# Four GNN layers in one kernel: node degrees on VectorE, a bias sum on GpSimd, and a newly planned order

## The chip, the cores and the metric

The kernel runs on all 8 NeuronCores of one Trainium2 chip (two dies of four). Each core has 16 of the 128 graphs and works alone. The metric is the device time of the slowest core in microseconds. Lower is better. All data are float32.

## What is computed

For each graph (128 nodes, `x` 128x256, `adj` 128x128) four layers follow each other, each as `x = layernorm(x + layer(x, adj))`. Cut to what matters here:

```python
# layer 0: 8 heads of 32
Xp = X @ Wp + bp;  Xc = Xp @ C;  attn = tanh(A * (Xc @ Xp.T));  out = relu(attn @ Xp)
# layer 1: H = (adj != 0), two hypergraph convolutions with a ReLU and a layernorm between
xw = x @ W.T;  Dn = 1 / (H @ w), w the first row of adj;  Be = 1 / H.sum(axis=1)
out = Dn * (H @ (Be * (H.T @ xw))) + b
# layer 2: three hops
e = leaky_relu(sj + si + ab);  transition = A * exp(e), rows normalised
H = sum over k of (Xk @ Wk[k] + bk[k]),  Xk+1 = transition @ Xk;  out = relu(H)
# layer 3
deg = sum(adj, axis=-1);  gate = sigmoid(deg * Wd + bd);  xg = x * gate
QK = sigmoid(xg @ Wqk.T + bqk);  scores = (QK @ QK.T) / 16 * adj, rows normalised
out = relu(scores @ xg @ Wl.T + bl + xg @ Wr.T)
```

## The kernel before

A core's 16 graphs are 8 pairs. Every step handles one pair (two graphs side by side, 128x512), and most steps exist eight times, once per pair. Products that need precision are split into a high and a low part (`_hi` and `_lo`) and done as three matmuls (`split_product`, L1563).

The order of work is written out. `PLAN` has, for each step, a due time per pair; each engine sorts its own steps by it (`timetable`) and issues them in that order. The times are used for nothing else: at run time an engine goes on when the semaphores a step waits for are there, and waits in place when they aren't. `BANK` names the PSUM bank of each product, and `claim` makes TensorE wait until the bank's last content has been read. `warm_up` (L1864) is a filling: one matmul of 128x512 on constants, which nobody reads; 74 of them stand in TensorE's order, 59 of these in about the first 40 us.

Steps that matter around the change:

- SyncE loads `xt` (`xt_in`, x turned, 256 KB per pair), `adj_t` (`adjT`, adj turned, 128 KB per pair), `x` and four blocks of weights `w0` to `w3` (384, 1028, 1027, 769 KB), `v1` and `v3` as broadcasts of 384 KB, and `v`, two rows with `bp`, `bk` and `ab`.
- `xp` (TensorE) is the first product of layer 0, with `wp_hi` and `wp_lo`; `xpT_turned`, `xcT`, `scores0_0` and `scores0_1` (L1630), the masks (VectorE), `tanh_0` and `tanh_1` (ScalarE), `headsT` (L1782), `heads` and `res0` follow.
- `inc`, `edge_n`, `edge_0`, `edge_1`, `inc_b` (VectorE, `edge_0` on GpSimd) prepare `prop` (L1928), which is layer 1's matrix; beside it `prop` has, per graph, a matmul of `adjT` by a column of ones (L1931): the degrees of layer 3.
- `shift_0` (VectorE) and `x_next_0` (ScalarE) end layer 0, `pxT` (L1654) is layer 1's first product. The rest of layers 1 to 3 of different pairs is interleaved.
- Once only: `once_w2_sum` (L1713) and `once_beta_turned` (L1722), each four products of a broadcast column by 128x256; `once_u` (L1680 to L1685), columns for layer 2; `once_bp` and `once_bk` (L1704), which broadcast one row over the partitions by a matmul with a row of ones.

Of the kernel before, what the change touches and what calls it, by code (L numbers as in the profile page):

```python
# [34 lines left out]
W0, W1, W2, W3 = NC * D + NC * P, NC * HID + NK * D + 2 * NK, 4 * NC * D + 3 * NC, NC * D + 2 * NC * D + NC  # L35
VROW = 3 * D + 2
# [91 lines left out]
    "once_w2_sum": [1305],
    "once_beta_w2": [1325],
    "gate_arg": [1379, 1630, 9163, 10436, 14076, 16607, 19546, 21130],  # L130
    "gate": [1469, 9097, 10314, 13996, 16267, 19089, 20982, 23021],
    "xcT": [1479, 2756, 4230, 6507, 8924, 11809, 13953, 16423],
    "once_w2_f": [1498],
    "xcT_read": [1569, 2864, 4325, 6597, 9015, 12011, 14049, 16542],
    "once_w2_hi": [1642],
    "scores0_0": [1647, 2994, 4614, 6738, 9698, 12107, 14211, 16772],
    "scores0_1": [1712, 3059, 4679, 6831, 9792, 12173, 14277, 16881],
    "once_wk0_hi": [1737],
    "once_w2_lo": [1751],
    "once_u": [1781],  # L140
    "once_wk12_hi": [1791],
    "mask_0": [1864, 3148, 4749, 6901, 9862, 12271, 14349, 16951],
    "once_bk": [1879],
    "once_wk12_lo": [1904],
    "mask_1": [1924, 3395, 4809, 6961, 9931, 12330, 14408, 17070],
# [1862 lines left out]
```

## Time and profile before

| | |
|---|---|
| runs | 272.27, 272.27, 272.51 us (median 272.27) |
| profiled execution | 272.56 us in time, 270.4 us of span on the slowest core (core 1) |
| spans of the cores | 269.0 to 270.4 us |
| busy, core 1 | PE 256.9 us (95%), DVE 230.8 (85%), ACT 160.2 (59%), POOL 97.5 (36%) |
| chain that ended last | PE 64%, DVE 17%, issue 10%, ACT 4%, POOL 4% |

PE is TensorE's matmuls, PEld its weight loads, DVE VectorE, ACT ScalarE, POOL GpSimd, SPq SyncE's queue of DMAs. A PE that is busy includes the fillings; consecutive matmuls overlap, so the distance from start to start tells more than the duration of one. The granted clock is 1.00 at 2.4 GHz and 0.50 at 1.2 GHz.

### The profile page before, as it was taken

Reading aid. Unit: us, or ns where it says so; the run is one execution under the profiler, and the core shown is the slowest. Engines: PE = TensorE matmul, PEld = TensorE weight load, DVE = VectorE, ACT = ScalarE, POOL = GpSimd, SP = SyncE. Lnnn points to the kernel's source line nnn. Section 1 sums busy time; section 2 is a strip of 40 time slices with the busy share of each in tenths; the row PEclk is TensorE's granted clock in tenths of the full one; section 3 lists DMA queues with packets and bytes.
Section 4 is the critical chain, followed back from the end, with each engine's and each line's share of the span. In section 5 each row is a group of like instructions: output and inputs, shape, how many; then the busy total and the mean of one; then the engine's idle time right before and its main releaser. Section 6 shows DMA issues by size and latency. Waiting matters only on the chain.

```text
span 270.4 us, 5675 instructions; the slowest of 8 cores (269.0 to 270.4 us)
## 1 busy us (share of the span) xinstructions
PE 256.9 (95%) x1984; PEld 221.2 (82%) x1984; DVE 230.8 (85%) x665; ACT 160.2 (59%) x327; POOL 97.5 (36%) x134
## 2 busy tenths in 40 slices
PE   6999999999999999999999999999999999989960
PEld 5897899898997998789878978988888898867740
DVE  2459288999988989998999999979999999989853
ACT  2345564747477656656677955767456747654541
POOL 3204136232332150355432304470355336451441
PEclk9999599999999999999999999999999999999996
DMA  6995213010100010001102001000000100101111
GB/s 154 302 317 144 78 42 105 15 39 2 40 4 0 2 39 2 1 5 38 41 0 78 4 0 41 0 2 1 4 0 0 41 0 4 39 2 39 41 39 39
DMA packets 7552, 11.78 MB, mean 44 GB/s; under 512 B 610, under 2 KB 5730, under 8 KB 7268
## 3 DMA queue, kind: packets, MB, share of 16 engines
q1 hardware_dynamic: 7524, 11.42, 14.0%
q8 instruction: 16, 0.26, 0.4%
q14 instruction: 12, 0.10, 0.1%
HBM read 9.32 MB, written 2.10 MB: 42 GB/s over the span
## 4 chain that ended last, share of the span: by engine, by line
PE 64%; DVE 17%; issue 10%; ACT 4%; POOL 4%; POOLq 0%; ACTq 0%; DVEq 0%
PE psum L1563 33%; PE psum L1864 6%; PE psum L1575 3%; PE psum L1916 2%; PE psum L1654 2%; PE psum L1782 2%; PE psum L1630 2%; PE psum L1755 2%; PE psum L1622 2%; PE psum L1615 2%; PE psum L1928 1%; DVE stats L1004 1%; DVE hop L1474 1%; DVE hid_stats L1205 1%; DVE zT_lo L999 1%
## 5 line engine op out<-in xcount | busy, mean ns | idle before, releaser
L564 POOL TENSOR_TENSOR rstd<-var_eps,minus_half 128x2 f32<-128x2 f32 x32 | 22.5, 706 | 31.1 <-DVE var_eps L1030 30.5
L1864 PE MATMUL psum<-ones_r 128*128 128x512 f32 x74 | 23.1, 448 | 2.0 <-DVE ones_r L1433 2.0
L1563 PE MATMUL psum<-wk_hi,xT_hi 128*128 128x512 f32 (+1 forms) x64 | 23.3, 364 | 0.0
L695 ACT ACTIVATE x<-res,shift,rstd 128x256 f32<-128x256 f32 x32 | 17.5, 595 | 7.4 <-DVE shift L1036 7.3
L1022 DVE TENSOR_TENSOR att<-psum,adjT 128x512 f32<-128x512 f32 x32 | 20.4, 680 | 1.6 <-PE psum L1630 1.5
L1563 PE MATMUL psum<-wk_hi,xT_lo 128*128 128x512 f32 (+1 forms) x64 | 21.7, 338 | 0.0
L1563 PE MATMUL psum<-wk_lo,xT_hi 128*128 128x512 f32 (+1 forms) x64 | 21.6, 338 | 0.0
L1864 PEld LDWEIGHTS psum<-ones_r 128*128 128x128 f32 x74 | 14.9, 216 | 5.2 <-DVE ones_r L1433 2.0
L1563 PE MATMUL psum<-w_hi,zT_hi 128*128 128x256 f32 x64 | 18.7, 292 | 0.0
L1563 PE MATMUL psum<-w_hi,zT_lo 128*128 128x256 f32 x64 | 18.0, 282 | 0.0
L1563 PE MATMUL psum<-w_lo,zT_hi 128*128 128x256 f32 x64 | 18.0, 282 | 0.0
L695 ACT ACTIVATE wts<-wts,shift,rstd 128x256 f32<-128x256 f32 x24 | 13.1, 598 | 6.7 <-DVE shift L1036 6.5
L613 POOL TENSOR_TENSOR xT_lo<-xt_in,xT_hi 128x512 fp32r<-128x512 f32 x8 | 10.3, 1286 | 18.6 <-ACT xT_hi L690 18.6
L572 POOL TENSOR_TENSOR y<-y,bk_bc 128x512 f32<-128x512 f32 x8 | 9.6, 1195 | 15.1 <-ACT y L971 15.1
L577 POOL TENSOR_SCALAR early<-early 128x512 f32<-128x512 f32 x8 | 5.0, 630 | 27.5 <-ACT early L869 27.5
L1563 PE MATMUL psum<-w_hi,pxT_hi 128*128 128x512 f32 x32 | 13.8, 432 | 0.0
L1563 PE MATMUL psum<-wlr_hi,xg_hi 128*128 128x512 f32 x32 | 13.5, 422 | 0.0
L1563 PEld LDWEIGHTS psum<-wk_hi,xT_hi 128*128 128x128 f32 x64 | 12.0, 188 | 1.7 <-DVE zT_lo L999 0.2
L1563 PEld LDWEIGHTS psum<-wk_hi,xT_lo 128*128 128x128 f32 x64 | 12.1, 188 | 1.4
L1563 PEld LDWEIGHTS psum<-wk_lo,xT_hi 128*128 128x128 f32 x64 | 12.1, 189 | 1.1
L646 POOL TENSOR_TENSOR wts<-wts,vec 128x512 f32<-128x512 f32 x8 | 10.5, 1317 | 6.4 <-ACT wts L944 6.4
L869 ACT ACTIVATE early<-psum,hbqk 128x256 f32<-128x256 f32 x16 | 6.7, 469 | 10.3 <-PE psum L1563 10.3
(206 smaller groups left out, 886.3 us busy)
## 6 DMA issues: line engine op xcount, KB each, us to landing
xt_in<-in_xt SPq DMA_DIRECT2D x8, 256.0 KB, 3.4
x<-in_x SPq DMA_DIRECT2D x8, 256.0 KB, 2.7
out<-wts SPq DMA_DIRECT2D x8, 256.0 KB, 2.1
wts<-in_w SPq DMA_DIRECT2D x1, 1028.0 KB, 10.4
wts<-in_w SPq DMA_DIRECT2D x1, 1027.0 KB, 13.3
adjT<-in_adj_t SPq DMA_DIRECT2D x8, 128.0 KB, 5.3
wts<-in_w SPq DMA_DIRECT2D x1, 769.0 KB, 13.8
vec<-in_v SPq DMA_DIRECT2D x2, 384.0 KB, 13.1
```

Source lines behind the costliest of these rows:

```text
L564: pool.tensor_tensor(rstd[k][:, :], var_eps[k][:, :], minus_half[:, :], ALU.pow) \
L572: pool.tensor_tensor(y0[:, :, 0:D], y0[:, :, 0:D], rows(bk_bc), ALU.add).then_inc(sem("y0_bias"), 1)
L613: pool.tensor_tensor(xT0_lo[p % 2][:, :, :, :], xt_in[p % 2][:, :, :, :], value(xT0_hi[p % 2][:, :, :, :]), ALU.subtract).then_inc(sem("xT ...
L646: pool.tensor_tensor(rz3[:, :, 0:D], rz3[:, :, 0:D], rows(bl_bc), ALU.add).then_inc(sem("r_bias"), 1)
L695: act.activation(dst[:, g, :], res[k][:, g, :], ACT.Identity, scale=rstd[k][:, g:g + 1], bias=shift[k][:, g:g + 1]).then_inc(sem(f"x{k + 1 ...
L869: last = act.activation(qk[:, c, :, :].rearrange("p g n -> p (g n)"), ps("qkT", p)[:, c * G * P:(c + 1) * G * P], ACT.Tanh, scale=0.25, bi ...
L1022: dve.tensor_tensor(att[p % 2][:, q, :, :, :], ps(f"att_{q}", p).rearrange("p (g c n) -> p g c n", g=G, c=NC), adjT[p][:, :, :].unsqueeze( ...
L1563: last = pe.matmul(dst, a, r, start=b == 0 and j == 0, stop=b == len(lhs) - 1 and j == 2)
L1575: last = pe.transpose(ps(name, p)[:, at:at + P], src[:, g, c * P:(c + 1) * P], ident[:, :])
L1615: last = pe.transpose(ps(f"zT_{g}", p)[:, k * P:(k + 1) * P], hid_relu[:, g, k * P:(k + 1) * P], ident[:, :])
L1622: pe.matmul(ps(f"hop1_{g}", p)[:, 0:D + 1], alpha[:, g, :], y12[:, g, D:2 * D + 1], start=True, stop=True).then_inc(sem(f"hop1_{g}"), 1)
L1864: pe.matmul(ps("warm_up", p), ones_r[:, :], ones_r[:, :].unsqueeze(1).to_broadcast([P, 4, P]), start=True, stop=True)
```

## The change

The degrees of layer 3 no longer come from TensorE. A second load brings `adj` in its natural layout (`adjN`, two buffers, 128 KB per pair) and VectorE sums its rows (`deg`, a `tensor_reduce`); `gate_arg` reads `deg` instead of `prop`. `prop` has two matmuls fewer per pair and `prop_read` is 2 columns narrower. `bk` comes as a broadcast load of 384 KB (`v2`), issued last of the first loads, and GpSimd adds its three parts; TensorE's `once_bk` and ScalarE's `once_bk_read` are gone. `ab` travels with `w2` and is added by VectorE in `once_e_const`; `once_u` has one matmul fewer. Some semaphores are merged. All orders (`PLAN`) and banks (`BANK`) are new, and `warm_up` stands 57 times in place of 74, of which 41 come before the due time of the first `pxT` (59 before).

```diff
+            def once_v_2_step(n, p):
+                sp.dma_start(vec2[:, :], v2.partition_broadcast(P)).then_inc(sem("v_2"), 16)
+
+            def adjN_loaded_step(n, p):
+                wait(sp, "deg", p - 1)
+                wait(sp, f"adjN{p % 2}_loaded", p // 2, 16)
+                sp.dma_start(adjN[p % 2][:, :, :], pair_at(adj, p * (G * P * P))).then_inc(sem(f"adjN{p % 2}_loaded"), 16)
...
+            def once_bk_step(n, p):
+                pool.wait_ge(sem("v_2"), 16)
+                pool.tensor_tensor(bk_bc[:, :], vec2[:, 0:D], vec2[:, D:2 * D], ALU.add).then_inc(sem("bk_bc"), 1)
+                pool.wait_ge(sem("bk_bc"), 1)
+                pool.tensor_tensor(bk_bc[:, :], bk_bc[:, :], vec2[:, 2 * D:3 * D], ALU.add).then_inc(sem("bk_bc"), 1)
...
+            def deg_step(n, p):
+                wait(dve, f"adjN{p % 2}_loaded", p // 2 + 1, 16)
+                wait(dve, "gate_arg", p - 1)
+                dve.tensor_reduce(deg[p % 2][:, :], adjN[p % 2][:, :, :], AX.X, ALU.add).then_inc(sem("deg"), 1)
...
-                wait(dve, "prop_read", n)
+                wait(dve, "deg", n)
                 wait(dve, "gate", p)
...
-                                                    scalar=prop[p][:, G * (P + 1) + g:G * (P + 1) + g + 1],
+                                                    scalar=deg[p % 2][:, g:g + 1],
...
-                    if co == 0:
-                        pe.matmul(ps("u", 0)[:, 2 * NC:2 * NC + 2], ones[32:33, :], vrow[32:33, 3 * D:3 * D + 2],
-                                  start=False, stop=False)
...
-                for k in range(3):
-                    last = pe.matmul(ps("bk", 0)[:, 0:D], ones[32:33, :], vrow[32:33, k * D:(k + 1) * D],
-                                     start=k == 0, stop=k == 2)
...
-                    pe.matmul(ps("prop", p)[:, g * (P + 1):(g + 1) * (P + 1)], inc[:, g, :], inc_b[:, g, :],
-                              start=True, stop=True)
-                    at = G * (P + 1) + g
-                    last = pe.matmul(ps("prop", p)[:, at:at + 1], adjT[p][:, g, :], ones[:, 0:1], start=True, stop=True)
+                    last = pe.matmul(ps("prop", p)[:, g * (P + 1):(g + 1) * (P + 1)], inc[:, g, :], inc_b[:, g, :],
+                                     start=True, stop=True)
```

The orders at the front, by the due times, until `pxT` of pair 0 (a number after a step is its pair, xN a row of fillings):

```
TensorE before: x12, prop 0, x3, bp, x3, xp 0, x9, xpT 0, x5, prop 1, x1, beta_turned, w2_sum, xcT 0, x4,
  scores0_0 0, x3, scores0_1 0, u, bk, xp 1, x5, headsT 0, x4, xp 2, heads 0, xpT 1, prop 2, x6, xcT 1, x4,
  xp 3, scores 1, pxT 0
TensorE after:  x16, bp, x3, prop 0, xp 0, xp 1, prop 1, w2_sum, xpT 0, x9, xcT 0, x4, scores0_0 0,
  scores0_1 0, u, beta_turned, x6, headsT 0, xp 2, heads 0, xpT 1, xp 3, prop 2, xcT 1, x3, scores 1, pxT 0
SyncE before: adj 0, xt 0, w_0, v, xt 1, adj 1, w_1, v_3, w_2, x0 0, xt 2, adj 2, adj 3, w_3, v_1, xt 3
SyncE after:  xt 0, xt 1, adj 0, adj 1, v_0, w_0, w_1, adjN 0, adjN 1, v_3, w_2, adj 2, xt 2, w_3, xt 3,
  x0 0, v_1, adj 3, v_2, adjN 2, adjN 3
VectorE after, from the first mask: mask_0, mask_1, u_col, e_const, mask_2, mask_3, beta_w2, wqk_lo, edge_1 2,
  inc_b 2, wk0_lo, wlr_lo, xp_read 1, res0 0, stats 0, xpT_lo 1, aggregate_0, var_0, deg_inv 2, inc 3,
  edge_n 3, deg 2, deg 3, edge_1 3, shift_0 0
```

## Rows read from the trace of the kernel before

**Rows 1.** The cores: span and mean granted clock of TensorE.

```profile
core 1: 270.4 us, clock 0.978
...
core 5: 269.0 us, clock 0.981
```

**Rows 2.** Core 1 by stage: us, busy PE, PEld, DVE, ACT, POOL, clock, DMA, GB/s.

```profile
25.00:30.00 5.00, 5.00 (x22) 4.24 (x22) 3.89 (x9) 2.90 (x5) 3.23 (x3) 0.63 0.33 94
30.00:35.00 5.00, 5.00 (x45) 3.60 (x45) 1.20 (x5) 1.72 (x4) 0.00 (x0) 0.68 0.11 30
...
160.00:200.00 40.00, 39.97 (x333) 35.16 (x332) 37.57 (x103) 24.92 (x53) 15.57 (x21) 1.00 0.03 8
200.00:230.00 30.00, 29.73 (x191) 26.50 (x190) 28.29 (x89) 19.32 (x45) 14.46 (x18) 1.00 0.03 10
```

**Rows 3.** PxT's matmuls (L1654) on core 1, then on core 5.

```profile
L1654 PE MATMUL psum<-prop,x x64: 270/275/377, 43.4 to 206.5; 128*128 128x128 f32 x64
...
L1654 PE MATMUL psum<-prop,x x64: 270/275/377, 41.9 to 205.0; 128*128 128x128 f32 x64
```

**Rows 4.** TensorE in order of time on core 1: start, us, line, what.

```profile
9.78 0.28 PE L1563 MATMUL psum<-wp_hi,xT_hi 128*128 128x256 f32 x1
...
11.20 2.26 PE L1864 MATMUL psum<-ones_r 128*128 128x512 f32 x9
...
16.02 1.89 PE L1722 MATMUL psum<-wts 128*128 128x256 f32 x8
...
17.74 1.89 PE L1713 MATMUL psum<-wts,gamma_m 128*128 128x256 f32 x8
...
19.28 0.47 PE L1563 MATMUL psum<-xpT_hi,c_hi 128*128 128x256 f32 x1
...
23.39 0.61 PE L1680 MATMUL psum<-wts 128*128 128x2 f32 x4
...
25.21 1.85 PE L1704 MATMUL psum<-att,ones 1*128 1x256 f32 x6
...
27.00 0.58 PE L1563 MATMUL psum<-wp_hi,xT_hi 128*128 128x256 f32 x1
...
29.72 2.33 PE L1864 MATMUL psum<-ones_r 128*128 128x512 f32 x5
...
31.99 1.63 PE L1782 MATMUL psum<-att,xp 128*32 128x128 f32 x32
...
43.41 1.16 PE L1654 MATMUL psum<-prop,x 128*128 128x128 f32 x8
```

**Rows 5.** Other engines and the weights' load on core 1, in order of time.

```profile
3.78 0.42 SPq L532 DMA_DIRECT2D wts<-in_w  x1
...
6.83 0.63 ACT L772 ACTIVATE wp_hi<-wts 128x512 fp32r<-128x512 f32 x1 [0.88 <-DMA wts<-in_w]
...
9.00 0.29 DVE L1505 TENSOR_SCALAR inc<-adjT 128x256 f32<-128x256 f32 x1 [0.32 <-DMA adjT<-in_adj_t]
...
14.42 1.05 ACT L840 ACTIVATE w_hi<-wts 128x1024 fp32r<-128x1024 f32 x1
...
wts<-in_w SPq DMA_DIRECT2D x1, 1028.0 KB, 10.4
```

**Rows 6.** TensorE in prop of a middle pair, in order of time.

```profile
46.14 0.28 PE L1931 MATMUL psum<-ones,adjT 128*128 128x1 f32 x2
46.28 0.47 PE L1928 MATMUL psum<-inc_b,inc 128*128 128x129 f32 x2
```

**Rows 7.** VectorE's groups by form: busy us, mean ns, idle before.

```profile
L1140 DVE TENSOR_REDUCE edge_n<-inc 128x2 f32<-128x256 f32 x8 | 3.3, 416 | 0.2
...
L1344 DVE SCALAR_TENSOR_TENSOR early<-wts,gamma_h,psum 128x256 f32<-128x256 f32 x4 | 1.7, 474 | 0.2 <-PE psum L1713 0.2
```

**Rows 8.** VectorE and GpSimd side by side, in order of time.

```profile
26.30 1.43 DVE L1505 TENSOR_SCALAR inc<-adjT 128x256 f32<-128x256 f32 x1
...
26.32 1.25 POOL L613 TENSOR_TENSOR xT_lo<-xt_in,xT_hi 128x512 fp32r<-128x512 f32 x1
```

More of the change, by code:

```diff
@@ L128 @@
[L128 to L145, printed above, removed]
-    "once_bk_read": [1964],
[3 rows of a table removed]
-    "once_u_col": [2102],
-    "tanh_1": [2114, 3592, 5133, 7285, 10218, 12600, 14598, 17260],
-    "once_wk0_lo": [2197],
-    "headsT": [2234, 3742, 5295, 7405, 10344, 12810, 14718, 18233],
@@ new lines @@
+    "once_v_3": [504],
+    "once_w_2": [552],
+    "edge_w": [626, 1068, 2028, 3445, 3769, 4617, 5375, 6324],
+    "inc": [632, 1003, 2035, 3168, 3680, 4669, 5251, 5782],
+    "once_w_3": [721],
+    "once_bp": [730],
+    "once_bp_read": [771],
+    "edge_n": [773, 1035, 2066, 3200, 3807, 4788, 5283, 6398],
+    "x0_loaded": [817, 2929, 4445, 6117, 8226, 10949, 13425, 15690],
+    "edge_0": [822, 1084, 2430, 3249, 3856, 4838, 5332, 6447],
+    "once_wp_hi": [846],
+    "edge_1": [848, 1120, 2496, 3299, 3982, 4890, 5544, 6472],
@@ new lines @@
+    "once_gamma_h": [1305],
+    "once_w1_lo": [1318],
+    "once_w2_sum": [1350],
+    "xpT_turned": [1524, 2839, 4312, 6005, 8817, 10973, 13619, 15485],
+    "once_w2_f": [1543],
+    "xpT_hi": [1587, 2902, 4375, 6156, 8880, 11177, 13789, 15560],
+    "xpT_lo": [1699, 2995, 4438, 6265, 8943, 11336, 14095, 15775],
+    "once_w2_hi": [1711],
+    "gate_arg": [1759, 1950, 9302, 10596, 14366, 16477, 19610, 21229],
+    "xcT": [1790, 3079, 4522, 6958, 9452, 11683, 14208, 16071],
+    "xpT_read": [1806, 3120, 4525, 6336, 9078, 11436, 14420, 15958],
@@ new lines @@
+    "headsT": [2530, 4031, 5734, 7743, 10549, 13066, 15167, 18376],
+    "once_wk0_lo": [2556],
+    "once_wlr_lo": [2630],
+    "headsT_read": [2679, 4152, 5856, 7937, 10674, 13188, 15288, 18526],
+    "once_b2_half": [2757],
+    "heads": [2796, 4268, 5932, 8069, 10786, 13292, 15528, 18640],
+    "res0": [2859, 4375, 6046, 8155, 10878, 13355, 15619, 18770],
+    "layer_stats_0": [2930, 4704, 6180, 8226, 10950, 13429, 15691, 18842],
+    "once_bk": [3037],
[5 rows of a table added]
+    "pxT": [3445, 5090, 6713, 8861, 12055, 13804, 16462, 19219],
@@ L301 @@
-    "xcT": [5, 4, 6, 1, 5, 1, 3, 5],
-    "xgT": [7, 3, 7, 1, 5, 2, 1, 7],
-    "xp": [7, 1, 6, 7, 3, 2, 4, 0],
-    "xpT": [6, 7, 0, 7, 3, 2, 7, 0],
[8 rows of a table removed]
[4 rows of a table added]
+    "beta_turned": [1],
+    "bp": [7],
+    "conv": [6, 1, 6, 4, 0, 1, 4, 2],
+    "gram": [4, 2, 6, 1, 1, 1, 6, 1],
+    "heads": [1, 5, 3, 3, 0, 1, 1, 6],
+    "headsT": [1, 5, 3, 3, 2, 1, 2, 6],
[7 rows of a table added]
+    "prop": [7, 6, 1, 2, 3, 6, 2, 6],
+    "pxT": [5, 3, 3, 0, 1, 2, 2, 5],
+    "qkT": [1, 2, 6, 1, 1, 5, 6, 1],
[6 rows of a table added]
+    "xcT": [5, 5, 5, 4, 2, 6, 6, 3],
@@ L434, in layers_kernel @@
         vrow = att[1][:, :, :, :, :].rearrange("p q g c n -> p (q g c n)")
+        adjN = [sb(f"adjN{k}", [P, G, P]) for k in range(2)]
+        deg = [sb(f"deg{k}", [P, G]) for k in range(2)]
         headsT = sb("headsT", [P, NC, G, P])
@@ L439, in layers_kernel @@
         inc_b = sb("inc_b", [P, G, P + 1])
-        prop = [sb(f"prop{k}", [P, G * (P + 2)]) for k in range(PAIRS)]
+        prop = [sb(f"prop{k}", [P, G * (P + 1)]) for k in range(PAIRS)]
         deg_m, deg_r = sb("deg_m", [P, G]), sb("deg_r", [P, G])
```

264 lines of the change are left out of this document (123 added, 141 removed), and 202 rows, old and new, of tables (BANK, PLAN).

## The prediction

> **What bounds the kernel now.** I read the cores first. The slowest, core 1, takes 270.4 us at a mean clock of 0.978, and core 5 takes 269.0 at 0.981 [rows 1]. So the clock loses something even here, and the cores differ by it. The table by stage shows where: from 25 to 35 us core 1's TensorE has a granted clock of 0.63 and 0.68, and 1.00 before and after until the very end [rows 2]. The two levels are 1.2 and 2.4 GHz. In the long middle TensorE is busy all the time and VectorE for 37.57 of 40 us, then 28.29 of 30 [rows 2]. Both are close to full there, so a stretch can lose little time by waiting, and it has no room in which to make up for a late start.
>
> The third view is the one that decides: the first matmul of `pxT` (the first product of layer 2) starts at 43.4 us on core 1 and at 41.9 on core 5, 1.5 us apart. The last pair's last one starts at 206.5 and 205.0, still 1.5 apart, and the ends are 1.4 apart [rows 1, 3]. What is lost or won before `pxT` of the first pair thus arrives at the end in full.
>
> So I read the front instruction by instruction [rows 4]. After the scores of pair 0, `once_u` takes from 23.39 to 25.21 with two columns per matmul, `once_bk` from 25.21 to 27.00 with one row, `xp` of pair 1 from 27.00 to 29.72 and five fillings until 31.99, where `headsT` of pair 0 begins. The same `xp` took 1.42 us for pair 0 (9.78 to 11.20). The clock had fallen during `once_bk`, after a stretch with almost nothing but narrow matmuls.
>
> **The change, first the front.** I go by the new order (the due times serve me only as an order, not as times).
>
> *Start.* `w_0` is now issued behind both `xt` and both `adj` loads, 1152 KB together with itself. The same 1152 KB had landed with the second `adj` load, at 9.00 against 6.83 for `w_0` before [rows 5]. `xp` of pair 0 then starts near 10.4 (9.0, plus two conversions of about 0.65) in place of 9.78. That is hidden: the next gate is `w_1`, which is still preceded by the same bytes. It was issued at 3.78 and landed 10.4 later, at 14.2, and its conversion by ScalarE takes 1.05 [rows 5]. `xp` of pair 1 (1.4) and `prop` of both pairs now run ahead of that, in time in which TensorE had fillings. TensorE then idles from about 13.6 until `gamma_h` is there, at 14.2 + 1.05 + 0.4 = 15.6. `once_w2_sum` takes 1.9 [rows 4], to 17.5. VectorE's queue puts `once_w2_f` (4 x 0.474 = 1.9 [rows 7]) ahead of `xpT_lo` (0.7, estimated from 0.416 for half its length [rows 7]), so `xcT` can start at 20.1. Before, `xcT` ran at 19.3, and from there to `once_u` it was 4.1 us. Three of the seven fillings between them go (0.25 each, from nine in 2.26 [rows 4]): `once_u` starts at 20.1 + 4.1 - 0.7 = 23.5, where it was 23.39. The front is level there, with `xp` of pair 1 already done and `once_beta_turned` still to do.
>
> *Then the gain.* Before: 31.99 - 23.39 = 8.6 us from `once_u` to `headsT`. Now `once_u` without the `ab` matmul 1.5 (that one is 2 of its 14 instructions, 0.3 of 1.8), `once_beta_turned` 1.9 [rows 4], six fillings 1.5: 4.9 us, so `headsT` at 28.4. The masks and tanhs of pair 0 must be done by then; they lie beside those three. The 3.6 us come from `once_bk` (1.8), from `xp` moved forward (2.7 as it ran at the low clock) and from fillings at that clock (2.3 for five, now 1.5 for six), less the 1.9 of `beta_turned`.
>
> From `headsT` to `pxT` of pair 0 it was 43.41 - 31.99 = 11.4 us. About 0.5 of it was low clock. The new order has 3 fillings there where the old one had 14, which is 2.75 us if nothing waits in their place. But something does: VectorE's queue now holds `inc` and `edge_n` of pair 3 and the two new reductions `deg` of pairs 2 and 3 ahead of `shift_0`, for which `x_next_0` and then `pxT` wait. The two reductions alone are 0.84. The bounds are 11.4 - 0.5 = 10.9 and 10.9 - 2.75 = 8.15; I take 9.6, nearly the middle. `pxT` then starts at 38.0 in place of 43.4: 5.4 us earlier, with bounds of 36.5 and 39.3.
>
> **The change, per pair.** *TensorE* loses two one-column matmuls per pair, 46.14 to 46.28 and once more: 0.28 us [rows 6]; five or six of the eight pairs come after `pxT`, 1.4 us where TensorE sets the pace. *VectorE* gains a `tensor_reduce` of 128x256 to 128x2 per pair. The row of `edge_n` is the same shape: 0.416 us, x8 = 3.3 us [rows 7]. Two run while it waits for loads; two are in the sum above; four (1.7 us) fall in the stretch in which VectorE is 94% busy. Bounds for the steady part: -1.4 (TensorE sets it) to +1.7 (VectorE does). I take +0.4. *GpSimd* gains two additions of 128x256 (half of `xT_lo`'s 1.25 [rows 8] each), once, near 30 us, while TensorE has other work. *SyncE* gains eight `adjN` loads of 128 KB and a 384 KB broadcast of `v2`. `v2` and the third `adjT`, `x0`, `v1` land up to 3 us later than before (640 KB more ahead, at the 1028 KB that came between 9.0 and 14.2 [rows 5], an estimate) and are all wanted near 30 us or later. A later `adjN` load waits for `deg` two pairs back; behind it in the queue wait `adj`, `xt` and `x0` loads that are due long after. So these cost nothing; if the cover were gone, it would be those 3 us.
>
> GpSimd can also hold VectorE up: `inc` took 1.43 us at 26.30 where it takes 0.29 [rows 5], with `xT_lo` on GpSimd from 26.32 to 27.57 [rows 8]. The Trainium skill (SBUF — State Buffer, section "Who interferes with whom") says that the port pair these two share is an exclusive lock held for a whole instruction and that a tensor_reduce never contends for it. The trace agrees: the eight reductions all took 0.41 to 0.42. By that rule `deg` costs its 0.42 each time; were it exposed as `inc` is, it could be up to 1.1 more at a time.
>
> **The clock.** What remains is whether it falls again. The worst stretch of the new front has `xp`, `prop`, an idle of some 2 us before `w2_sum`; the second worst is the scores, the 1.5 us of `once_u` and then `beta_turned`, with four matmuls per pass and full width. Before, narrow work ran on for 3.6 us (`once_u` and `once_bk`), now for 1.5, but there are fewer fillings and a true idle. I think that some core falls once more likely than not. Its price, from the two cores that differ by about one such stretch, is 1.4 to 1.5 us at the end [rows 1, 3].
>
> **The sum**, against the profiled execution (270.4 us of span, 272.56 in time, so 2.1 around it; the median of the runs is 0.3 lower at 272.27). Start 38.0, from `pxT` to the end as before 270.4 - 43.4 = 227.0, steady part +0.4, one low stretch +1.4: span 266.8. With 2.1 around it 268.9, and less 0.3: 268.6 us. I say 268.5.
>
> **Rivals.**
> 1. *The clock stays high on all cores.* For it: the long narrow stretch is broken up. Against it: the idle near 14 us and 18 fillings fewer ahead of `pxT`. Then 268.5 - 1.4 = 267.1. The Trainium skill (TensorE: Matmul & The Clock Gate, "What's actually happening") says that the low clock is the default and activity releases it. By that rule a filling left out costs only where nothing else is running, and it is the idle near 14 us that decides.
> 2. *The clock falls in both places*, or the first time just at `once_w2_sum`, which would double its 1.9, and all that waits behind it: 270.1 and up to 271.5. For it: the time is that of the slowest of eight cores, and each of them can fall on its own.
> 3. *The new middle is worse (slower than before).* In the re-planned order a chain passes through VectorE in more places (`deg`, then `gate_arg`, `edge_1`, `shift` behind it). Its price is per pair; to eat 3.8 us in the 227 it takes 0.5 us in each of eight pairs, which is one reduction of 0.42 and one short wait per pair. At 0.65 us per pair it ends at 273. Against it: two of the eight are in idle time, and TensorE gets 0.28 back.
> 4. *Nothing changes*: the front's waits are set by the loads, and fillings merely showed them. Then `pxT` begins near 43 again and the time is 272.3. Against it: the 3.6 us between `once_u` and `headsT` are no wait; nothing was loaded then and TensorE ran through.
>
> **Chances.** Forecast (one low stretch) 0.43, its own range 267.5 to 269.6; no low stretch 0.22; two 0.19; worse middle 0.11; nothing 0.05. Range 265.5 to 271.6: the lower end is rival 1 with a start of 36.5; the upper end is rival 2 with a `pxT` at 39.3. Within 0.2% (0.5 us) is about what a measurement of this kernel can't tell from no change. Faster 0.85, same 0.05, slower 0.10.
>
> **What would show it.** `pxT` of the first pair at 37 to 39 us; `once_u` near 23.5 and `headsT` near 28.4; the first `xp` after 10 us; a TensorE wait for `gamma_h` near 14 to 15.6; 64 matmuls of `pxT` whose last start is as much earlier as the first; VectorE's share up by 3.3 us. The granted clock between 13 and 30 us on each core tells the forecast from rivals 1 and 2. Wrong it would be if `pxT` is early and the end isn't: then the middle took it. The estimate I trust least is the 9.6 us between `headsT` and `pxT`.

## The result, and the profile after

The changed kernel takes 263.9 us (median; 263.0 to 264.5) where the kernel before takes 272.4 on the same chip: a ratio of 0.969, 95% interval 0.966 to 0.972. I had said 268.5, with a range from 265.5. The sign is right and the size is not: 8.5 us gained, 3.8 forecast. Executions in which the cores of a die ran at a much lower clock than the others are left out of every time and average here.

The profiled execution took 263.0 us, the fastest of the four, with a span of 261.2. The cores of the changed kernel (span, mean granted clock):

```profile
core 0: 259.1 us, clock 0.992
...
core 2: 261.1 us, clock 0.985
...
core 4: 261.2 us, clock 0.984
```

By stage, core 4 (columns as in [rows 2]):

```profile
25.00:30.00 5.00, 5.00 (x60) 4.19 (x59) 4.61 (x12) 3.41 (x6) 2.56 (x4) 1.00 0.55 170
30.00:35.00 5.00, 4.84 (x60) 4.20 (x59) 4.50 (x15) 3.44 (x8) 3.19 (x5) 1.00 0.68 152
35.00:40.00 5.00, 2.95 (x18) 2.79 (x18) 4.97 (x13) 2.23 (x5) 2.65 (x3) 0.80 0.72 166
...
160.00:200.00 40.00, 40.00 (x318) 36.10 (x318) 37.56 (x115) 26.65 (x58) 19.21 (x23) 1.00 0.05 15
```

From 25 to 35 us the clock is 1.00 where it was 0.63 and 0.68 [rows 2]. A new bad place stands at 35 to 40: TensorE busy for 2.95 of 5 us, VectorE for 4.97, clock 0.80. The long middle looks as it did.

`pxT`, core 4 and then core 0 (as [rows 3]):

```profile
L1673 PE MATMUL psum<-prop,x x64: 271/275/377, 34.6 to 196.3; 128*128 128x128 f32 x64
...
L1673 PE MATMUL psum<-prop,x x64: 271/275/377, 34.3 to 194.3; 128*128 128x128 f32 x64
```

TensorE's front, core 4 (as [rows 4]; `once_w2_sum` is 14.22, `xcT` 18.51, `once_u` 21.64, `beta_turned` 23.00, `headsT` 26.29, `prop` of pair 3 37.85):

```profile
10.83 0.39 PE L1582 MATMUL psum<-wp_hi,xT_hi 128*128 128x256 f32 x1 [0.45 <-DVE wp_lo L1011]
...
14.22 1.89 PE L1717 MATMUL psum<-wts,gamma_m 128*128 128x256 f32 x8
...
18.51 0.35 PE L1582 MATMUL psum<-xpT_hi,c_hi 128*128 128x256 f32 x1
...
21.64 0.61 PE L1697 MATMUL psum<-wts 128*128 128x2 f32 x4
...
23.00 1.97 PE L1726 MATMUL psum<-wts 128*128 128x256 f32 x8
24.62 1.74 PE L1868 MATMUL psum<-ones_r 128*128 128x512 f32 x6
26.29 1.08 PE L1786 MATMUL psum<-att,xp 128*32 128x128 f32 x32
...
34.60 1.20 PE L1673 MATMUL psum<-prop,x 128*128 128x128 f32 x8
37.85 1.04 PE L1932 MATMUL psum<-inc_b,inc 128*128 128x129 f32 x4 [2.05 <-DVE inc_b L1141]
```

The last row is the new hole: 2.0 to 2.1 us of idle TensorE in front of `prop` of pair 3, on all eight cores. On cores 2, 4 and 7 the clock falls to 0.50 right behind it, and these three end at 261.1 or 261.2, the other five at 259.1 to 260.5. From `pxT` to the end it is 226.4 to 226.6 us with that fall and 224.8 to 225.2 without, against 227.0 before: the fall costs about 1.5, and without it this part is 2 us shorter than before. Of the other three executions only the mean clocks are known: five, five and all eight cores lie at 0.980 to 0.986, as those three do (0.984 and 0.985), the others at 0.991 to 0.993.

What fills the hole is read from VectorE and GpSimd side by side, core 4:

```profile
33.89 1.50 DVE L1398 TENSOR_SCALAR inc_b<-inc,edge_r 128x128 f32<-128x128 f32 x2
...
35.49 1.03 DVE L1172 SCALAR_TENSOR_TENSOR node_r<-prop,deg_r 128x2 f32<-128x2 f32 x1
...
37.05 0.70 DVE L1141 TENSOR_TENSOR inc_b<-adjT,ones 128x2 f32<-128x2 f32 x1
...
33.84 1.27 POOL L623 TENSOR_TENSOR xT_lo<-xt_in,xT_hi 128x512 fp32r<-128x512 f32 x1 [0.40 <-ACT xT_hi L707]
35.18 1.32 POOL L632 TENSOR_TENSOR x_rest<-x,b_half 128x512 f32<-128x512 f32 x1
36.47 1.25 POOL L623 TENSOR_TENSOR xT_lo<-xt_in,xT_hi 128x512 fp32r<-128x512 f32 x1
```

Two elements per partition take 1.03 us, and `inc_b` three times its usual 0.49, while GpSimd works through three tensors without a pause.

### The profile page after: what moved, and what is told of

Its sections match the earlier page's. It is cut to its first block, busy times and chain, and to the rows that moved or that the text cites. A ratio compares the mean times of both kernels' runs of the same rounds, so it can differ in the third digit from the quotient of the medians.

```text
span 261.2 us, 5586 instructions; the slowest of 8 cores (259.1 to 261.2 us)
## 1 busy us (share of the span) xinstructions
PE 245.1 (94%) x1927; PEld 212.6 (81%) x1927; DVE 230.2 (88%) x673; ACT 158.2 (61%) x326; POOL 100.4 (38%) x136
## 4 chain that ended last, share of the span: by engine, by line
PE 76%; DVE 9%; issue 7%; POOL 3%; ACT 3%; POOLq 0%; ACTq 0%; DVEq 0%
PE psum L1582 44%; PE psum L1868 4%; PE psum L1594 3%; PE psum L1920 3%; PE psum L1786 3%; PE psum L1649 3%; PE psum L1735 3%; PE psum L1641 2%; PE psum L1673 2%; PE psum L1634 2%; PE psum L1759 2%; PE psum L1810 1%; PE psum L1932 1%; POOL wts L656 1%; POOL s_lo L616 1%
## 5 line engine op out<-in xcount | busy, mean ns | idle before, releaser
L574 POOL TENSOR_TENSOR rstd<-var_eps,minus_half 128x2 f32<-128x2 f32 x32 | 23.1, 724 | 33.1 <-DVE var_eps L1041 32.4
L1582 PE MATMUL psum<-wk_hi,xT_hi 128*128 128x258 f32 (+1 forms) x64 | 22.8, 356 | 0.1
L1582 PE MATMUL psum<-wk_hi,xT_lo 128*128 128x258 f32 (+1 forms) x64 | 21.8, 340 | 0.0
L1582 PE MATMUL psum<-wk_lo,xT_hi 128*128 128x258 f32 (+1 forms) x64 | 21.7, 339 | 0.0
L1868 PE MATMUL psum<-ones_r 128*128 128x512 f32 x57 | 17.8, 453 | 2.0 <-DVE ones_r L1452 2.0
L632 POOL TENSOR_TENSOR x_rest<-x,b_half 128x512 f32<-128x512 f32 x8 | 10.8, 1348 | 13.6 <-DVE res L1164 11.1
L1868 PEld LDWEIGHTS psum<-ones_r 128*128 128x128 f32 x57 | 11.9, 220 | 4.7 <-DVE ones_r L1452 2.0
L656 POOL TENSOR_TENSOR wts<-wts,vec 128x512 f32<-128x512 f32 x8 | 10.5, 1307 | 11.5 <-ACT wts L956 11.4
L623 POOL TENSOR_TENSOR xT_lo<-xt_in,xT_hi 128x512 fp32r<-128x512 f32 x8 | 10.9, 1363 | 10.2 <-ACT xT_hi L707 10.2
L881 ACT ACTIVATE early<-psum,hbqk 128x256 f32<-128x256 f32 x16 | 6.7, 470 | 13.3 <-PE psum L1582 13.3
L1063 DVE SCALAR_TENSOR_TENSOR wts<-psum,node_r,vec 128x512 f32<-128x512 f32 x16 | 11.9, 745 | 2.1 <-PE psum L1582 1.9
L1582 PE MATMUL psum<-w_hi,pxT_hi 128*128 128x512 f32 x32 | 13.3, 416 | 0.0
```

Of the source, the lines that this page charges most:

```text
L574: pool.tensor_tensor(rstd[k][:, :], var_eps[k][:, :], minus_half[:, :], ALU.pow) \
L623: pool.tensor_tensor(xT0_lo[p % 2][:, :, :, :], xt_in[p % 2][:, :, :, :], value(xT0_hi[p % 2][:, :, :, :]), ALU.subtract).then_inc(sem("xT ...
L632: pool.tensor_tensor(x1_rest[:, :, :], xs[1][:, :, :], rows(b2_half), ALU.add) \
L656: pool.tensor_tensor(rz3[:, :, 0:D], rz3[:, :, 0:D], rows(bl_bc), ALU.add).then_inc(sem("r_bias"), 1)
L1063: dve.scalar_tensor_tensor(out=hid[:, g, :], in0=ps(f"hid_{g}", p), scalar=node_r[:, p, g:g + 1], in1=b1_bc[:, :], op0=ALU.mult, op1=ALU.a ...
L1582: last = pe.matmul(dst, a, r, start=b == 0 and j == 0, stop=b == len(lhs) - 1 and j == 2)
```

## The experiments

**The parts alone, in the old order.** First `bk`: `once_bk` moved away from `once_u`, nothing else.

```diff
-    "once_bk": [1879],      "once_bk_read": [1964],
+    "once_bk": [2700],      "once_bk_read": [2745],
```

> The kernel before, with one step moved: once_bk stands behind prop of pair 2 instead of right behind once_u, its read likewise. The work is the same. Theory A (the front: the low clock behind the narrow stretch of once_u and once_bk is a good part of what the change gained): the narrow stretch is 1.8 us in place of 3.6, the clock falls later or not at all, headsT of pair 0 starts near 28 to 29 in place of 32.0, and the end is 1.4 to 2.8 us earlier (269.5 to 270.9). Theory B (the gain is TensorE work taken away and the clock hardly matters): 272.3, no change. Theory C (the gain is the middle of the new order): 272.3 too.

Measured: 270.9 us, ratio 0.994 (0.993 to 0.996). `headsT` at 27.9 to 29.1 us in place of 31.1 to 32.0. On six cores the clock doesn't fall here any more; on cores 1 and 6 it still does, at 25.9 and 25.5 us. So the narrow stretch is real, but moving it is worth only 1.6 us at the end.

```diff
-    pe.matmul(ps("bk", 0)[:, 0:D], ones[32:33, :], vrow[32:33, k * D:(k + 1) * D], ...)
+    sp.dma_start(vec2[:, :], v2.partition_broadcast(P))
+    pool.tensor_tensor(bk_bc[:, :], vec2[:, 0:D], vec2[:, D:2 * D], ALU.add)
```

> The kernel before, with bk summed by GpSimd from a late load and nothing else of the change (apart from merged semaphores). Theory A: 1.8 us of once_bk and up to 2.8 us of low clock go: 267.7 to 269.1 us, ratio 0.983 to 0.988. Theory B: the 1.8 us alone, 270.5. Theory C: less than 1 us.

Measured: 270.5, ratio 0.992 (0.991 to 0.994). `pxT` comes at 38.9 to 40.3, 3 us earlier, but from there to the end it is 228.0 in place of 227.0, with a new wait of 0.5 us for `inc_b` right behind. A third of the gain is given back at once. Whether the additions on GpSimd or the earlier `pxT` do that, no run separates. The clock falls at 25.7 us on core 6 alone.

Then the degrees. The first try, and the same with `bk`, put the second `adjN` load behind the `xt` of pair 3.

```diff
+    "adjN_loaded": [410, 950, 1640, 2000, 9170, 10440, 14080, 16610],
+    "deg": [1360, 1600, 9150, 10420, 14060, 16590, 19530, 21120],
```

> The kernel before, with the degrees by VectorE (deg ahead of each gate_arg, adjN loads) and nothing else of the change. Theory A: TensorE gets 0.28 us per pair back, VectorE pays 0.42: between -1.4 and +1.7, I say 272.3 +- 0.7, with the clock falling as before. Theory B: clearly faster, 2 us or more (270 or less). Theory C: no change.

> The kernel before with both parts (bk by GpSimd, degrees by VectorE) in the old order with its 74 fillings and the old load order. What is then missing to the changed kernel's 263.9 is what the new order brings. Theory A: 267.5 to 269, so that the new order brings 4 to 5 us. Theory B: 266 or less, the order brings 2 or less. Theory C: 271 or more, the order brings nearly everything.

Measured: 280.3 (ratio 1.028) and 280.6 (1.029). These say nothing of the degrees and much of a queue: VectorE waits at `deg` of pair 1, and masks and `node_r` wait behind it (first kernel, core 1, waits).

```profile
DVE deg L1230 <- DMA adjN<-in_adj: 9.0, 1, 9.0
```

With the first two `adjN` loads right behind `w_1` (`"adjN_loaded": [410, 412, ...]`):

> The kernel before with only the degrees moved to VectorE, this time with the first two adjN loads issued right behind w_1, so that deg of pair 1 doesn't wait for the xt and adjT loads of pair 3 as it did in the run with 280.3 us. Theory A (front): degrees worth nothing by themselves, 271.5 to 273.5 (256 KB more ahead of w_2 and xt, a little later once_u). Theory B (TensorE's 0.28 us per pair counts, and VectorE's 0.41 doesn't): from pxT to the end 225 to 226 in place of 227, time 270.5 to 271.5. VectorE as the bound of the middle: from pxT to the end 228 to 229, time 273.5 to 275.

> The kernel before with both parts (bk by GpSimd from the late load, degrees by VectorE), in the old order with the old fillings, adjN.0 and adjN.1 right behind w_1. If the two parts alone give the gain: 264 to 266. If the new order, loads and the fewer fillings are needed: about what bk by GpSimd alone gave (270.5) plus or minus 1: 269.5 to 271.5.

Measured: 272.2, ratio 1.001 (0.999 to 1.003), and 271.6, ratio 0.996 (0.994 to 0.998). From `pxT` to the end it is 228.8 to 229.3 and 229.4 to 230.1. I had put the reduction of the last pair at 222 us, where VectorE is busy for 9.8 of 10 us. In the next kernels it runs at about 177, and those of pairs 2 and 3 are due near 30; the later `adjN` loads move with them.

```diff
-    "deg": [1360, 1600, 9150, 10420, 14060, 16590, 19530, 21120],
+    "deg": [1360, 1600, 3060, 3090, 9523, 10733, 14585, 16640],
```

> The kernel before with the degrees on VectorE as in the run with 272.2 us, but the last six reductions placed earlier (pairs 2 and 3 at about 30 us, the last at about 170 in place of 222, where VectorE was at 98%). If the 1.8 us that the reductions cost there were the placing of the last: from pxT to the end 227 to 227.5 in place of 228.8, time 270.6 to 271.4. If the reductions cost on VectorE in the old order wherever they are (it is the new order that has room): 228.5 to 229, time 272.

> The kernel before with both parts of the change in the old order and with the old fillings: bk by GpSimd from the late load, degrees by VectorE with the reductions placed as in the run with 272.25 us (last one at about 170). It gives what the parts are worth together when neither is badly placed. Sum of the parts as measured (bk by GpSimd 0.9923, reductions well placed 0.9976): 0.990, 269.8 us, from pxT to the end 228 to 228.5. If it is under 266, most of the 8.4 us is the two parts; if 269 to 271, the new order of the work makes the larger share.

Measured: 272.3, ratio 0.998 (0.996 to 1.000), with 227.3 to 227.6 from `pxT` on in the profiled execution, 1.4 us less than with the first placing. The time doesn't show it: it was 272.2 there. A time is that of the slowest core, and in five of the nine executions of the better placed kernel one or two cores end some 2 us behind the rest, at a lower mean clock. Averaged over all cores, the span is 269.7 us in the kernel before, 269.7 with the first placing and 268.4 with the second. So the degrees are worth 1.3 us to the average core in the old order, and 0.3 to the time.

With both parts 270.1, ratio 0.991 (0.988 to 0.994), 227.9 to 228.6. **So the two parts together, in the old order, give 2.3 of the 8.5 us**, and 2.0 of that is `bk`. By the average span it is 3.0 (266.7 us) of 8.9 (260.8 in the changed kernel).

**The changed kernel with its degrees back on TensorE**: the reverse of the degrees' part of the change, the new order kept.

> The changed kernel with the degrees back on TensorE (two one-column matmuls per pair behind prop's), no adjN loads and no deg reductions. Theory A (the 8.4 us came from the front: load order, narrow products, fillings, GpSimd's bk; moving the degrees is worth about nothing): 263 to 265 us; the hole before prop.3 shrinks by the two reductions (0.7 us), since VectorE comes to inc_b.3 sooner. Theory B (the part after pxT is shorter because TensorE lost 0.28 us per pair): pxT at 34 to 35 us as in the changed kernel, from pxT to the end 226.5 to 227 on a core without a fall of the clock in place of 225, time 265 to 266.5. Theory C (the new order in the middle is what gives): no change of the length after pxT, 225.

Measured: 267.6, ratio 0.982 (0.980 to 0.983), by the ratios 3.5 us slower than the changed kernel. The same part that brings next to nothing in time in the old order brings 3.5 in the new one; by the average span it is 1.3 and 2.7. On the slowest core two things add up. From `pxT` to the end it is 226.8 without a fall and 228.3 to 228.4 with one (225.0 and 226.5 in the changed kernel): 1.8. And `w_1` took 11.1 to 11.5 us to land on three cores (7.8 to 9.4 in the changed kernel), which moved their `pxT` to 36.6 and later, from 34.5 to 35.4 on the other five; I can't say whether the missing `adjN` loads behind it did that, so only the 1.8 is shown to be the degrees' own. The clock falls behind the hole on six cores rather than three, but the slowest core has that fall in both kernels. The stretch from the first `pxT` to the end, on cores without a fall there: the kernel before (core 5), both parts in the old order (core 0), degrees on TensorE in the new order (core 5), the changed kernel (core 0).

```profile
41.90:269.00 227.10, 215.65 (x1699) 186.74 (x1695) 205.76 (x600) 139.75 (x291) 84.47 (x110) 0.98 0.06 19
```

```profile
37.90:265.90 228.00, 214.93 (x1675) 184.20 (x1675) 207.32 (x607) 140.68 (x293) 85.43 (x111) 0.99 0.07 22
```

```profile
35.00:261.90 226.90, 213.55 (x1701) 187.24 (x1696) 204.72 (x600) 139.21 (x293) 87.26 (x111) 0.99 0.06 20
```

```profile
34.30:259.10 224.80, 211.49 (x1676) 184.39 (x1676) 204.79 (x605) 139.33 (x293) 87.03 (x111) 0.99 0.08 23
```

TensorE's busy time falls by 2.1 us (213.55 to 211.49) in the new order and by 0.7 in the old; the idle time, span less busy, stays at 13.3 in the new order and rises from 11.5 to 13.1 in the old. The five `prop` that come after `pxT` all run within some 40 us of it, and by the `pxT` of the third pair 1.2 of the 2.1 us have arisen.

**The load order.** The changed kernel with the old front order of loads, and the kernel before with the new one:

```diff
-    "once_w_0": [312], "once_w_1": [360], "adjN_loaded": [408, 456, ...
+    "once_w_0": [168], "once_w_1": [408], "adjN_loaded": [915, 920, ...
```

> The changed kernel with the loads of the front issued in the old order (w_0 behind the first xt and adjT; w_1 behind the second pair; adjN.0 and adjN.1 behind the fourth adjT), all else as changed. Theory A with the load order as a source (w_1 lands at 12.4 in place of 14.2, which made once_u 1.9 us earlier): xp.0 at 9.8, w2_sum 1 to 2 us later, once_u at 23 to 23.5, pxT 36 to 36.5, time 265 to 266. Rival (the order of loads is worth nothing, since the queue is full either way and w2_sum waits for VectorE): 263.9, once_u at 21.6. Late adjN: deg.0 and deg.1 wait until about 17 to 18; VectorE's queue behind them (node_r is ahead) could hold xcT by up to 2 us more, then 267.

```diff
-    "xt_loaded": [120, 312, ...  "adj_loaded": [72, 360, ...  "once_w_0": [168]
+    "xt_loaded": [72, 120, ...   "adj_loaded": [168, 216, ... "once_w_0": [312]
```

> The kernel before with only the loads of the front in the new order (both xt and both adjT ahead of w_0 and w_1; v moved behind them). If the load order is a source of the gain by itself: w_1 lands 1 to 2 us earlier, once_u and pxT 1 to 2 us earlier, time 270.3 to 271.5. If the old order of TensorE's work (w2_sum behind beta_turned, xp of pair 1 late) sets it: 272 to 272.6. xp of pair 0 later by 0.6 to 1.1 us and once_beta_turned pushed: 272.5 to 273.3.

Measured: 278.7 (ratio 1.021) and 278.5 (1.023). Both orders of loads are bad with the other's order of work. In the first, `deg` waits for `adjN` and all of VectorE behind it, until `xcT` (core 4):

```profile
31.36 0.55 PE L1582 MATMUL psum<-xpT_hi,c_hi 128*128 128x256 f32 x1 [10.16 <-DVE xpT_lo L1011]
```

In the second, TensorE waits 2 us near 8 us, and on cores 1, 3 and 6 the clock falls behind that; this is core 6, where three fillings then take 1.63 us:

```profile
8.45 0.80 PE L1928 MATMUL psum<-inc_b,inc 128*128 128x129 f32 x2 [2.03 <-DVE inc_b L1379]
...
10.19 1.63 PE L1864 MATMUL psum<-ones_r 128*128 128x512 f32 x3
```

The landing of `w_1` by itself was left to one more run, `adjN` behind `w_2` and the first two reductions right ahead of their `gate_arg`:

```diff
-    "adjN_loaded": [408, 456, ...     "deg": [1277, 1432, ...
+    "adjN_loaded": [557, 560, ...     "deg": [1755, 1945, ...
```

> The changed kernel with the first two adjN loads issued behind v_3 and w_2 in place of right behind w_1, and deg of pairs 0 and 1 just ahead of their gate_arg, so that nothing on the way to xcT waits for them. If what is issued right behind w_1 shares its bandwidth (10.4 us to landing before, with w_2 close behind; 9.0 with two loads of 128 KB between): w_1 lands 0.7 to 1.4 us later, w2_sum and once_u as much later, 264.6 to 265.5. If only its place in the queue counts: w_1 lands as in the changed kernel, 263.5 to 264.3. If the reductions ahead of xpT_lo were on the way to xcT: once_u 0.4 to 0.8 us earlier, 263.1 to 263.6.

Measured: 269.4, ratio 0.988 (0.986 to 0.991), far above all three expectations. `w_1` lands 8.6 to 10.2 us after its issue (7.8 to 9.4), `once_w2_sum` starts at 13.9 to 14.9: a quarter of a us late, no more. The loss is behind it: `headsT` comes 7 to 8 us after `once_u` in place of 4.7. VectorE and GpSimd, core 5:

```profile
22.36 2.37 DVE L1141 TENSOR_TENSOR inc_b<-adjT,ones 128x2 f32<-128x2 f32 x1
24.66 1.44 DVE L1524 TENSOR_SCALAR inc<-adjT 128x256 f32<-128x256 f32 x1
...
22.24 2.47 POOL L638 TENSOR_TENSOR wk_lo<-wts,wk_hi 128x1024 fp32r<-128x1024 f32 x1 [10.16 <-ACT wk_hi L974]
24.65 1.29 POOL L623 TENSOR_TENSOR xT_lo<-xt_in,xT_hi 128x512 fp32r<-128x512 f32 x1
```

An operation on two elements per partition (0.15 us) arrived just behind a GpSimd operation of 2.47 us and took 2.37; the masks of pair 0 stood behind it. Two reductions moved in the queue had made them meet: in the changed kernel the same operation starts on this core at 21.00, 0.4 us ahead of GpSimd's, and takes 0.16. TensorE then waits up to 3.4 us for `headsT`, and on seven cores the clock falls at 23 to 32 us, which the changed kernel's doesn't; that is part of the loss.

**The clock.** Three one-row products put back behind `once_u`, in the changed kernel:

```diff
+                for k in range(3):
+                    pe.matmul(ps("narrow", 0)[:, 0:D], ones[0:1, :], vrow[0:1, 0:D], start=k == 0, stop=k == 2)
```

> The changed kernel with three more one-row products of 256 columns right behind once_u (what once_bk was), whose result nobody reads. If the long stretch of narrow products is what let the clock fall before: the granted clock falls at about 25 to 26 us on all eight cores, beta_turned and the fillings behind it take twice their time, pxT of pair 0 moves from 34.6 to 38 (1.5 for the products, 1.4 to 2 for the clock), time 266.5 to 268. If the clock falls for another reason (the fillings, the scores): pxT moves by 1.5 us at the most and the time is 264.5 to 265.5. If all of it is hidden by loads: 263.9.

Measured: 268.8, ratio 0.986 (0.982 to 0.989). The clock falls at 23 to 26 us on all eight cores, `pxT` comes at 39.0 to 40.0. TensorE on core 0, never idle:

```profile
23.34 1.56 PE L1707 MATMUL psum<-att,ones 1*128 1x256 f32 x6
24.83 3.68 PE L1731 MATMUL psum<-wts 128*128 128x256 f32 x8
27.96 1.94 PE L1873 MATMUL psum<-ones_r 128*128 128x512 f32 x6
```

Products of 1.5 us cost 4.9 us at the end: the same row on `beta_turned` was 1.97 without them. Eight fillings in the hole before `prop` of pair 3:

> The changed kernel with eight more fillings (1.97 us) in the hole of 2.05 us in front of prop of pair 3. If the idle is what makes the clock fall on three of the eight cores at 38 us: no core falls there, all ends within 259 to 260, time 262 to 262.9 (the slowest cores gain the 1.6 us less what fillings overrun). If the fall isn't due to the idle: 263.5 to 264.5, with the same cores falling. If the fillings stand in the way of prop.3: every core later by up to 0.5 us.

Measured: 264.0, ratio 0.966 (0.962 to 0.970), no faster. But no core's clock falls at 38 us, and from `pxT` on it is 225.0 to 225.8 on all eight. The idle does make the clock fall. What hid the gain is the front, where `pxT` came at 34.8 to 36.8. `w_1` landed 8.9 to 10.3 us after its issue in that execution. On cores 0, 4 and 6 `headsT` waited 0.8 to 2.1 us for `tanh_1`, longest on core 6, the slowest. And on core 1 the clock was low already from 12.5 to 15.9 us, in a front that has the changed kernel's order. TensorE had waited there for `wp_lo`, which needs `w_0`, and `xp` slows down from 12.47 on:

```profile
11.43 0.38 PE L1576 MATMUL psum<-wp_hi,xT_hi 128*128 128x256 f32 x1 [1.79 <-DVE wp_lo L1005]
...
12.36 0.28 PE L1576 MATMUL psum<-wp_lo,xT_hi 128*128 128x256 f32 x1
...
12.85 0.42 PE L1576 MATMUL psum<-wp_lo,xT_hi 128*128 128x256 f32 x1
```

In the changed kernel's own trace core 1 has the same wait, 1.71 us, without a fall.

**The hole.** Only the two reductions behind `inc_b` of pair 3; then that and GpSimd's `xT_lo` of one pair behind `x1_rest`:

```diff
-    "deg": [1277, 1432, 3233, 3266, ...      "xT0_lo": [489, 627, 2306, 2672, 3381, ...
+    "deg": [1277, 1432, 3365, 3366, ...      "xT0_lo": [489, 627, 2306, 2672, 3506, ...
```

> The changed kernel with only deg of pairs 2 and 3 moved behind inc_b of pair 3; GpSimd's order as in the changed kernel. If the two reductions (0.73 us) are the hole: it shrinks from 2.05 to about 1.3 us and fewer cores fall, 262.5 to 263.5. If it is GpSimd's xT_lo holding VectorE's inc_b (1.50 in place of 0.49): inc_b.3 comes earlier, ahead of xT_lo, takes 0.49, and the hole is 0.7 or less, 262 to 262.8. If both stay: 263.5 to 264.5.

> The changed kernel with deg of pairs 2 and 3 moved behind inc_b of pair 3 in VectorE's queue, and on GpSimd xT_lo of one pair moved behind x1_rest of pair 0, so that it doesn't run beside inc_b, node_r and the attention step of pair 3. If the hole before prop.3 comes from VectorE's queue and from GpSimd holding it: the hole shrinks from 2.05 to under 0.8 us, inc_b.3 takes 0.49, no core's clock falls at 38 us, time 262 to 263. If VectorE sets the pace of the stretch whatever the order: the wait moves to another product within 5 us and the time is 263.5 to 264.5.

Measured: 263.5, ratio 0.968 (0.965 to 0.971), and 262.4, ratio 0.962 (0.961 to 0.964). The reductions alone change nothing on seven cores: the hole stays at 2.1 us, and the clock falls behind it on cores 0 and 1. Core 5 and then core 6, the exception, with a hole of 1.0 (VectorE, then GpSimd):

```profile
33.62 1.53 DVE L1398 TENSOR_SCALAR inc_b<-inc,edge_r 128x128 f32<-128x128 f32 x2
...
35.15 0.72 DVE L1231 TENSOR_REDUCE deg<-adjN 128x2 f32<-128x256 f32 x2
...
33.79 1.28 POOL L623 TENSOR_TENSOR xT_lo<-xt_in,xT_hi 128x512 fp32r<-128x512 f32 x1 [0.40 <-ACT xT_hi L707]
```

```profile
33.42 0.48 DVE L1398 TENSOR_SCALAR inc_b<-inc,edge_r 128x128 f32<-128x128 f32 x2
...
33.66 1.38 POOL L623 TENSOR_TENSOR xT_lo<-xt_in,xT_hi 128x512 fp32r<-128x512 f32 x1 [0.47 <-ACT xT_hi L707]
```

On core 6 the second of the two `inc_b` has just started when `xT_lo` comes, at 33.66; on core 5, 0.2 us later, it finds `xT_lo` there. With `xT_lo` moved, `inc_b` takes 0.48 on every core and the hole is 0.7 to 0.8, with 0.5 behind it for `xT_lo` itself (core 5):

```profile
35.79 0.68 PE L1932 MATMUL psum<-inc_b,inc 128*128 128x129 f32 x4 [0.75 <-DVE inc_b L1141]
36.95 0.39 PE L1582 MATMUL psum<-wp_hi,xT_hi 128*128 128x256 f32 x1 [0.48 <-POOL xT_lo L623]
```

No core's clock falls, and `pxT` to the end is 224.3 to 224.9 on all. The slowest, core 4, still loses 2.3 us in front of `headsT`, which waits for `tanh_1`. Two further attempts at the same place: the reductions in VectorE's idle moments near 29 and 32 us, with the conversion of Wqk behind `tanh_1`; and `xT_hi` behind `x_next_0` on ScalarE, `x1_rest` later on GpSimd (first and second line).

```diff
+    "deg": [1277, 1432, 2800, 3090, ...   "once_wqk_hi": [2415], "once_wqk_lo": [2580]
+    "xT0_hi": [..., 3370, 3560, ...       "x1_rest": [3640, ...
```

> The changed kernel with: deg of pairs 2 and 3 moved forward into two idle moments of VectorE (0.36 us at 29.1 and 0.40 at 31.9); xT_lo of one pair behind x1_rest of pair 0 on GpSimd, as in the run with 262.4 us; and the conversion of Wqk, which reads w_3, behind tanh_1 of pair 0 on ScalarE, because on two cores of earlier runs headsT waited 1.3 and 2.3 us for tanh_1 behind it. Theory (the hole before prop.3 is VectorE's queue and GpSimd's hold on it): the hole is under 0.5 us on every core, no fall of the clock at 38 us, headsT 4.7 us behind once_u on all eight cores, spans 258 to 259.5, time 261 to 262. Rival (the reductions cost as much wherever they are put, since something late is behind them): 262.2 to 262.8.

> The changed kernel with the order mended in four places: deg of pairs 2 and 3 behind inc_b of pair 3; on ScalarE the conversions xT_hi of two pairs behind x_next_0 and pxT_hi of pair 0 (one of 0.6 us stood ahead of x_next_0, for which pxT waits); on GpSimd x1_rest of pair 0 behind the two xT_lo; the conversion of Wqk behind tanh_1. Theory (what is ahead of x_next_0 and inc_b in the three queues sets pxT and prop.3): pxT 0.4 to 0.6 us earlier than in the run with 262.4 us (7.6 us behind headsT), holes before prop.3 and xp.4 together under 1.2 us, no core's clock falls, 261 to 261.8. If xT_lo then waits for its conversion and xp of pair 4 for it: 262 to 262.6, no better. If inc_b falls beside xT_lo again: holes of 2 us and 263.5.

Measured: 262.1, ratio 0.961 (0.959 to 0.963), and 262.4, ratio 0.964 (0.961 to 0.966): the same as the 262.4 above within the intervals. `headsT` is now 4.7 us behind `once_u` on all cores, as expected, but `pxT` is 8.6 to 9.3 behind `headsT` in place of 8.1. Each removed wait came back one step later, in the last as 1.2 us before `prop`. All three beat the changed kernel, by 0.5 to 0.7%; only the last one's interval touches its.

## Why the prediction was wrong, step by step

1. **The front, before `pxT`: 34.6, not 38.0** (my lower bound was 36.5). `once_u` came at 21.6 where I had 23.5, `headsT` followed after 4.65 (forecast 4.9), `pxT` 8.3 after that (forecast 9.6).
   - The step that failed is "the next gate is `w_1`", landed 10.4 later, at 14.2, with its TensorE wait until 15.6; it accounts for 1.4 of the 1.9 us at `once_u`, since `once_w2_sum` came at 14.2. I had taken 10.4 from core 1, where `w_hi` starts at 14.42 [rows 5]. But 10.4 was the slowest of the eight; the others have 8.0 to 9.3. And `w_hi` starts at the same place where the load had landed at 11.8. The kernel before, core 3 (ScalarE, then the load):

```profile
13.77 0.60 ACT L690 ACTIVATE xpT_hi<-psum 128x512 fp32r<-128x512 f32 x1 [3.90 <-PE psum L1575]
14.27 1.05 ACT L840 ACTIVATE w_hi<-wts 128x1024 fp32r<-128x1024 f32 x1
```

```profile
wts<-in_w SPq DMA_DIRECT2D x1, 1028.0 KB, 8.0
```

   - So the gate was no load: `w_hi` stood in ScalarE's queue behind `xpT_hi`, which waited 3.9 us for TensorE. The row of `w_hi` has no wait for a load beside it, and I had read the two times as cause and effect because they matched. On all eight cores `w_hi` starts 4.6 us behind the first `xp`, wherever the load landed. The new order has `w_hi` ahead of `xpT_hi`, and only now does `w_hi` wait for the load, until 12.4 (core 4):

```profile
12.40 1.06 ACT L857 ACTIVATE w_hi<-wts 128x1024 fp32r<-128x1024 f32 x1 [1.60 <-DMA wts<-in_w]
```

   - TensorE doesn't wait for it even so. On six cores `once_w2_sum` starts 3.4 us behind the first `xp`, with TensorE busy between the two; on core 2, where `w_hi` starts 1.2 us earlier, it comes no earlier. Only on cores 0 and 6 it is 0.4 and 0.3 us later than that. So the gate is the first `xp`, which waits for `w_0` and which I had called hidden. The changed kernel, core 2 (ScalarE, then TensorE):

```profile
11.20 1.06 ACT L857 ACTIVATE w_hi<-wts 128x1024 fp32r<-128x1024 f32 x1 [0.32 <-DMA wts<-in_w]
```

```profile
14.29 1.89 PE L1717 MATMUL psum<-wts,gamma_m 128*128 128x256 f32 x8
```

   - The run with `adjN` behind `w_2` moves the landing by 0.2 us on average and `once_w2_sum` by as much. The second miss is the 9.6 between `headsT` and `pxT`, named there as the estimate trusted least: 8.3 is near its lower bound of 8.15. The two new reductions beside `shift_0` cost little there, since VectorE had 0.8 us of idle ahead (0.36 and 0.40), and moved away they gave only 0.15.
2. **The steady part: -2.0, not +0.4** (bounds -1.4 to +1.7; outside). The step that failed is the sum for a pair, with VectorE's 1.7 weighed against TensorE's 1.4, and the reordering costed at nothing. The old order with both parts gives 227.9 to 228.6, +1.0 to +1.6, inside my bounds; the new order takes that to 225.0, 3 us. By the other way round, the new order without the degrees has 226.8, only 0.2 below the kernel before, and in it the degrees give TensorE's 1.4 and some more (1.8), and VectorE's 1.7 does not appear. So neither of the two has a worth of its own here. This is the largest miss in kind: rival 3 supposed a new order could be worse, and none of mine that it could be better.
3. **The low clock: the price right, the place wrong.** 1.5 measured, 1.4 forecast. But no core of the changed kernel's trace falls from 13 to 30 us: the 2 us of idle before `w2_sum` that I expected don't exist. The fall is behind a hole I hadn't foreseen, after `pxT`. Three cores of eight have it, so the slowest one has it. That one low stretch fits the sum is luck: I had no such hole in it. And the front isn't safe: with the same order core 1 of the run with eight more fillings fell at 12.5 us. The Trainium skill (TensorE: Matmul & The Clock Gate, "What's actually happening") has the low clock as the default that activity lifts. These runs agree: with 18 fillings fewer ahead of `pxT` no core of the changed kernel's trace lost its clock there, where TensorE had full products to do, and eight in the hole kept it on all eight.
4. **What lies around the span**: 1.8 in the profiled execution (forecast 2.1), and the median lies 0.9 above it (forecast 0.3 below). These lift the time by 0.9, so that an error of 5.6 us in the span is one of 4.6 in the time.
5. **Right**: that what `pxT` gains arrives at the end, in the changed kernel (with `bk` alone a third was lost again); that narrow work dropped the clock (the run that puts it back shows it); that a reduction takes 0.41 and isn't held by GpSimd (0.72 for two at 35.15 above, beside `x_rest`), and that GpSimd holds other operations of VectorE. I had written this last down and then given it no price. The Trainium skill (SBUF — State Buffer, section "Who interferes with whom") says that issue order and not the form of the operation decides who blocks; cores 5 and 6 above agree, 1.53 against 0.48 for the same instructions.

What stays open: which of the several hundred changed positions make the new order 3 us shorter after `pxT` than the old one with both parts; what the 18 fillings fewer gave ahead of `pxT`, since no run changes them alone; why of eight cores with the same hole some lose the clock and others don't; and whether the two small loads behind `w_1` protect it (without them 11.5 us to landing on one core in one run and 10.2 in the other; with them at most 9.7 in the changed kernel and five of its variants, and 10.3 in another).
